# A conv, attention and expert-FFN kernel: score tiles of the coming pair in rounds 2 to 13 instead of 5 to 13

## The chip, the cores and the metric

The kernel runs on one core of one Trainium2 chip. The metric is the device time of one execution in microseconds, taken as the median of several executions. TensorE (PE) multiplies matrices, VectorE (DVE), ScalarE (ACT) and GpSimd (POOL) work on elements, and SyncE (SP) issues most of the transfers between DRAM and on-chip memory. Each engine runs its own list of instructions in the order in which they were written, and they wait for each other by semaphores.

## The reference

Thirty-two images of 256 channels and 14 x 14 = 196 positions go through a spectral filter with a 1x1 convolution, an attention layer and a layer of experts:

```python
f = rfft(x over channels) * wfilt ; d = irfft(f)
x = x + gelu(einsum('btchw,oc->btohw', d, conv_w) + conv_b)
t = tokens(x)                                   # 32 x 196 tokens of 256
q, k, v = split(ln(t) @ w_qkv + b_qkv)          # 16 heads of 16
q, k = layernorm(q) * q_scale + q_bias, layernorm(k) * k_scale + k_bias
t = t + softmax(q @ k.T / sqrt(16)) @ v @ w_proj + b_proj
scores = softmax(ln(t) @ gate_w.T); top-2 of 8 experts
t = t + sum(weight_e * ffn_e(ln(t))) + ffn_shared(ln(t))
```

The softmax over keys needs each query's largest score. How that maximum is made is what the change is about.

## The kernel before

Two images make a pair of 392 tokens; there are 16 pairs. `attention` runs a software pipeline over the pairs, and behind it `experts` runs the routed experts tile by tile. The function `schedule` writes the pipeline's order once, and each of the five engines calls it with its own functions. An `iteration(j, u)`, called a turn here, belongs to pair 2j + u and has 16 rounds. In each round TensorE makes one set of scores of the turn's own pair, in SC[0] (`rounds`), ScalarE takes the exponentials, and TensorE multiplies those of the round before with V. Into these rounds other work is laid:

- the front of the pair after the next: transforms, convolution, norms, queries and keys, in stages 0 to 8 by `HALF_AT` and `STAGE_AT`; stage 8 is in the tail, behind round 15;
- the back of the pair before (`post`): in round 2 TensorE turns the finished tokens (L1066), in round 3 it makes the router's logits (L1072);
- the shared expert of an earlier pair: its tokens are turned in rounds 0 and 2 (`turns`, L1168), the first half is a burst in round 4 (`slices`, L1189), the second half is in the rounds of `RESULT_AT` (`results`, L1202). It begins in the third turn;
- the maxima of the coming pair (`tile`): for each of 16 score tiles TensorE makes the scores in SC[1] (L1093, which is also the line of the turn's own scores; in the trace a tile reads `SC<-KS,QS`, the turn's own scores `SC<-QS,KS`) and VectorE takes the largest over the keys (L866). There is one SC[1], so each tile waits for the maximum of the one before. In round 14 `centre` turns the maxima and sends them to the stack QS, for the next turn.

The tables at the top say which rounds get which work. `TILES_AT[r]` lists the tiles of round r. Within a round, the first tile of the list stands ahead of the front's work, or, in a round of `RESULT_AT`, behind it and ahead of the result; a second tile stands behind both.

The stacks QS and KS of a pair are filled by `front` on SyncE in stage 8: HI and LO, the pair's queries and keys as two half-precision parts, are written to DRAM (L390, L391), and when that is done twelve reads of 98 KB bring them back in the layout that the scores need (L401, six for QS, then six for KS). Tile 0 of the pair waits on TensorE for all twelve:

```python
if s == 0:
    pe.wait_ge(stack_in[u], 12 * 16 * (j + 1))
    if not (isinstance(a, int) and a == 0):
        pe.wait_ge(mt_evac, a)
else:
    pe.wait_ge(mx_done, STEPS * a + s)
```

The stage 8 of a pair is in the tail of a turn, and its tiles are in the next turn. Fifteen turns have tiles; those of the first pair are made before the first turn, by `FIRST_TILES`.

Of the kernel before, what the change touches and what calls it, by code (L numbers as in the profile page):

```python
# [37 lines left out]
STAGE_AT = (1, 4, 5, 7, 9, 11, 13, 14)  # L38
BURST = 4
TILES_IN_BURST = {}  # L40
TILES_AT = [()] * 5 + [(0,), (1, 2), (3,), (4, 5), (6, 7), (8, 9), (10, 11), (12, 13), (14, 15)] + [()] * 2
FIRST_TILES = {2: (0, 1), 3: (2, 3), 4: (4, 5, 6), 5: (7, 8, 9), 6: (10, 11, 12), 7: (13, 14, 15)}
LOAD_AT, HIGH_AT, LOW_AT, STORE_AT = (0, 4, 8, 11), (6, 9, 11, 13), (7, 10, 12, 14), (8, 10, 12, 15)
RESULT_AT = {6: 0, 7: 1, 8: 2, 9: 3, 11: 4, 12: 5, 13: 6, 15: 7}
# [67 lines left out]
def attention(nc, keep, entry_d, ws_d, rows_t, x, filt, cst, conv_wT, conv_b, wqkT, bqk, qk_sb, wv, bv, wp, bp,  # L112
# [3 lines left out]
    with ctx:  # L116
# [139 lines left out]
        def schedule(eng, front, rounds, tile, centre, tail, post, shared_weights, turns, slices, results,  # L256
# [9 lines left out]
            def iteration(j, u, ahead=2):  # L266
# [3 lines left out]
                for r in range(STEPS):  # L270
# [3 lines left out]
                    if not (isinstance(j, int) and 2 * j + u == 0):  # L274
                        post(r, c + 1, ahead == 2)
                    tiles = TILES_AT[r] if ahead >= 1 else ()
                    if not r in RESULT_AT:
# [1278 lines left out]
```

## Time and profile before

| | us |
|---|---|
| median of 3 executions | 2059.79 |
| lowest and highest | 2059.73, 2061.41 |
| the profiled execution, its time | 2053.59 |
| the profiled execution, its span | 2051.8 |
| start up to the first turn (0 to 145) | TensorE busy 80.99 of 145 |
| the turns (145 to 1310) | TensorE busy 1010.43 of 1165 |
| the last two pairs' rest and the way to the experts (1310 to 1467) | TensorE busy 119.50 of 157 |
| the experts (1467 to the end) | TensorE busy 573.05 of 584.8 |

The trace's times count from the start of the span. A timeline merges equal instructions that follow each other; its columns are the start, the length of the merged group, the engine, the line, the operation, what it writes and reads, the count, and in brackets the idle time of the engine just before and what ended it. Matmuls of 32-bit operands are recorded as two each.

### The profile page before, as it was taken

The page shows a single profiled execution, that of the slowest core. Times are in us where ns is not written, and L with a number is a line of the kernel's source. Part 1 is how long each engine was busy: PE and PEld are TensorE (multiplying, and loading weights), DVE is VectorE, ACT ScalarE, POOL GpSimd, SP SyncE. Part 2 cuts the span into 40 slices and gives each one's busy share as a digit, 9 for nine tenths or more (in the row PEclk, how much of TensorE's full clock was granted, in tenths as well). Part 3 has the DMA queues.
Part 4 walks back from the last instruction along what each step waited for, and adds up shares of the span by engine and source line. Part 5 has one row for each costly group of instructions (what it writes and reads, how often), then busy time and mean ns, then how long its engine had stood idle before and what let it go on. Part 6 is the DMA issues. An engine that isn't in the chain of part 4 may idle for free. (4 is left out here: it accounts for less than half of the span.)

```text
span 2051.8 us, 44500 instructions
## 1 busy us (share of the span) xinstructions
PE 1784.0 (87%) x14280; PEld 1222.8 (60%) x14280; DVE 1218.3 (59%) x2874; ACT 916.7 (45%) x1526; POOL 851.8 (42%) x947
## 2 busy tenths in 40 slices
PE   4657789899889888888889988886899999999997
PEld 2223345455445445454555555555799989989996
DVE  1344657657657566565576576453566666666665
ACT  1224445545545545545545444542344444444443
POOL 1211132532532533523424523452455555555554
PEclk7768899999999999999999998998999999999999
DMA  3304322332432322323314314216532323222222
GB/s 116 79 18 93 86 64 73 90 77 69 90 81 65 86 70 69 91 64 77 94 48 95 73 50 86 55 29 241 178 51 44 50 49 46 49 49 46 49 49 41
DMA packets 125996, 150.12 MB, mean 73 GB/s; under 512 B 18958, under 2 KB 105026, under 8 KB 125504
## 3 DMA queue, kind: packets, MB, share of 16 engines
q1 hardware_dynamic: 99808, 117.50, 22.0%
q0 software_dynamic: 25792, 29.87, 9.0%
q8 instruction: 79, 1.29, 0.3%
q10 hardware_dynamic: 288, 1.22, 0.2%
q14 instruction: 29, 0.24, 0.0%
HBM read 90.79 MB, written 58.19 MB: 73 GB/s over the span
## 5 line engine op out<-in xcount | busy, mean ns | idle before, releaser
L686 ACT ACTIVATE PR<-SC 98x784 f32<-98x784 f32 x256 | 210.8, 823 | 412.9 <-PE SC L1093 404.2
L1300 ACT ACTIVATE H<-hp,B1E 128x256 f32<-128x256 f32 x448 | 212.3, 474 | 337.7 <-PE hp L1437 337.0
L866 DVE TENSOR_REDUCE MX<-SC 98x4 f32<-98x784 f32 x256 | 249.2, 974 | 105.5 <-PE SC L1093 105.1
L1437 PE MATMUL hp<-XT,W1H 128*128 128x256 f16 x1792 | 298.9, 274 | 1.9 <-SPq L1285 1.9
L1437 PE MATMUL hp<-XT,W1L 128*128 128x256 f16 x896 | 245.4, 274 | 0.0
L1447 PE MATMUL yp<-W2H,HH 128*128 x896 | 245.1, 274 | 0.0
L1447 PE MATMUL yp<-W2L,HH 128*128 x896 | 245.0, 273 | 0.0
L1447 PE MATMUL yp<-W2H,HL 128*128 x896 | 245.0, 273 | 0.0
L1336 DVE TENSOR_TENSOR HL<-H,HH 128x256 f16<-128x256 f32 x448 | 191.3, 427 | 15.5
L1397 POOL DMA_INDIRECT out<-Y,DEST x112 | 183.5, 1638 | 31.7 <-issue 17.5
L517 POOL TENSOR_TENSOR LO<-QC,HI 128x784 f16<-128x784 f32 x32 | 58.3, 1821 | 320.2 <-DVE HI L858 320.2
L1437 PEld LDWEIGHTS hp<-XT,W1H 128*128 x1792 | 176.1, 98 | 23.2 <-issue 2.1
L1093 PE MATMUL SC<-KS,QS 48*98 48x196 f16 x1024 | 97.8, 271 | 79.0 <-DVE MX L866 76.9
L1202 PE MATMUL AV<-S2H,HHS 128*98 128x256 f16 x512 | 145.9, 285 | 5.9 <-DVE HLS L952 3.0
L1133 PE MATMUL AV<-PR,V 98*32 98x196 f32 x2048 | 143.0, 352 | 8.8 <-ACT PR L686 8.8
L1093 PEld LDWEIGHTS SC<-KS,QS 48*98 48x98 f16 x1024 | 43.7, 122 | 173.5 <-DVE MX L866 103.4
L1341 DVE SCALAR_TENSOR_TENSOR Y<-yp,B2E 128x256 f32<-128x256 f32 x112 | 42.4, 420 | 176.2 <-PE yp L1447 176.2
L530 POOL TENSOR_TENSOR XR<-XNT,XR 98x1024 f16<-98x1024 f32 x16 | 34.1, 2129 | 263.8 <-DVE XR L812 263.8
L1189 PE MATMUL F<-XC,S1H 128*128 128x392 f16 x512 | 131.0, 338 | 13.3 <-ACT RQ L634 11.3
L553 POOL DMA_INDIRECT entry_d<-ENTRY,SLOT x128 | 125.0, 976 | 40.4 <-issue 40.4
L1202 PE MATMUL AV<-S2L,HHS 128*98 128x256 f16 x512 | 141.4, 276 | 0.0
L1202 PE MATMUL AV<-S2H,HLS 128*98 128x256 f16 x512 | 141.4, 276 | 0.0
(181 smaller groups left out, 3696.9 us busy)
## 6 DMA issues: line engine op xcount, KB each, us to landing
WC<-in_w SPq DMA_DIRECT2D x64, 256.0 KB, 4.5
FL<-in_filt SPq DMA_DIRECT2D x16, 588.0 KB, 7.3
QS<-split_d SPq DMA_DIRECT2D x96, 98.0 KB, 4.0
KS<-split_d SPq DMA_DIRECT2D x96, 98.0 KB, 5.1
ws_d<-WCH_H SPq DMA_DIRECT2D x64, 128.0 KB, 1.8
ws_d<-WCH_L SPq DMA_DIRECT2D x64, 128.0 KB, 1.9
X<-in_x SPq DMA_DIRECT2D x16, 392.0 KB, 6.3
split_d<-HI SPq DMA_DIRECT2D x16, 392.0 KB, 3.4
```

Of the source, the lines that this page charges most:

```text
L553: nc.gpsimd.indirect_dma_start(entry_d, bass.IndirectOffsetOnAxis(ap=SLOT[:, k:k + 1], axis=0), ENTRY[:, c, i, 1:3], None).then_inc(sent, 16)
L686: nc.scalar.activation(PR[s % 3].rearrange("p h i n -> p h (i n)"), SC[0][0:TT, :, 0:NT], ACT.Exp, scale=HD ** -0.5).then_inc(ex_done, 1)
L866: nc.vector.tensor_reduce(MX[:, 0:2, 2 * pp:2 * pp + 2, combo], SC[1][0:TT, :, 0:NT].rearrange("p h (i n) -> p h i n", i=2), AX.X, ALU.max ...
L1093: mm = nc.tensor.matmul(slot[0:TT, hh, i * HW:(i + 1) * HW], lhs[r, pair0 + i, at:at + TT], rhs[r, pair0 + i, width:width + HW], start=Tru ...
L1133: mm = nc.tensor.matmul(AV[32 * h:32 * h + 32, 0, quad % 2 * HW:(quad % 2 + 1) * HW], V[u][:, 2 * img + kt, 4 * quad + h, :], PR[p % 3][:, ...
L1189: mm = nc.tensor.matmul(F[:, f % 2, 0:NT], w[:, at], XT[:, x, :], start=(k == 0 and w is S1H and x == k), stop=(k == CT - 1 and w is S1L))
L1202: mm = nc.tensor.matmul(AV[0:TT, 1, t % 2 * C:(t % 2 + 1) * C], h[:, f, t * TT:(t + 1) * TT], w[:, f * C:(f + 1) * C], start=(f == 0 and h ...
L1300: nc.scalar.activation(H[f % 4][:], hp[f % 4][:, 0:SLOTS], ACT.Gelu, bias=bias[:, f:f + 1], scale=1.0 / WSCALE).then_inc(gelu_done, 1)
L1336: nc.vector.tensor_tensor(HL[:, f, :], H[f % 4][:], HH[:, f, :], ALU.subtract).then_inc(hl_done, 1)
L1397: nc.gpsimd.indirect_dma_start(out, bass.IndirectOffsetOnAxis(ap=DEST[:, u, s:s + 1], axis=0), Y[u][:, s, :], None, compute_op=ALU.add).th ...
L1437: mm = nc.tensor.matmul(hp[f % 4][:, 0:SLOTS], w[:, at], XT[:, x, :], start=(k == 0 and w is w1h and x == k), stop=(k == CT - 1 and w is w1l))
L1447: mm = nc.tensor.matmul(yp[s][:, 0:C], h[:, f, s * P:(s + 1) * P], w[:, at], start=(f == 0 and h is HH and w is w2h), stop=(f == FT - 1 an ...
```

## The change

One table is replaced; nothing else in the file differs.

```diff
-TILES_AT = [()] * 5 + [(0,), (1, 2), (3,), (4, 5), (6, 7), (8, 9), (10, 11), (12, 13), (14, 15)] + [()] * 2
+TILES_AT = [(), (), (0,), (1,), (), (2,), (3, 4), (5,), (6, 7), (8,), (9, 10), (11,), (12, 13), (14, 15)] + [()] * 2
```

Tiles 0 and 1 now stand in rounds 2 and 3, ahead of the burst of round 4. Round 5 has tile 2. Two tiles stand in rounds 6, 8, 10, 12 and 13; rounds 9 and 11 have one. TensorE and VectorE get another order; those of ScalarE, GpSimd and SyncE are the same row by row.

On TensorE, rounds 2 and 3 of the fourth turn. `XR` turned is the shared expert's, `F<-K,T` the token transposes, `F<-GC,T` the logits, `F<-G,M` the convolution, `SC<-KS,QS` a tile:

```order
 L1168 MATMUL AV<-IDH,XR 98x128 x8
 L1066 MATMUL F<-K,T 98x128 x8
+L1093 MATMUL SC<-KS,QS 98x196 x4
 L1093 MATMUL SC<-QS,KS 98x196 x4
 L1133 MATMUL AV<-PR,V 32x196 x4
 L1072 MATMUL F<-GC,T 98x8 x8
+L1093 MATMUL SC<-KS,QS 98x196 x4
 L997 MATMUL F<-G,M 128x392 x2
 L1093 MATMUL SC<-QS,KS 98x196 x4
```

Tile 0 has come in between the token transposes and round 3's scores, and tile 1 behind the logits.

On TensorE at the end of round 9 of the same turn (`AV<-S2..` is a result of the shared expert):

```order
 L1202 MATMUL AV<-S2L,HHS 98x256
 L1202 MATMUL AV<-S2H,HLS 98x256
-L1093 MATMUL SC<-KS,QS 98x196 x4
 L1093 MATMUL SC<-QS,KS 98x196 x4
 L1133 MATMUL AV<-PR,V 32x196 x4
```

The round's second tile, behind its result, is gone; round 10's scores follow the result. Round 11 has the same difference.

On VectorE between rounds 1 and 4 (L832 and L833 are the last steps of the spectral filter, L885 and L887 the copy of round 4):

```order
 L832 TENSOR_TENSOR G<-G,RQ 128x392
 L833 TENSOR_TENSOR G<-G,RQ 128x392
+L866 TENSOR_REDUCE MX<-SC 98x2x2 x2
 L885 STREAM_SHUFFLE OS<-AV 128x392
 L887 COPY OC<-AV 128x392
```

The maxima of tiles 0 and 1 stand behind the filter and ahead of the copy.

## Rows read from the trace of the kernel before

**Rows 1.** The page's first line: busy time, share of the span, instructions.

```profile
PE 1784.0 (87%) x14280; PEld 1222.8 (60%) x14280; DVE 1218.3 (59%) x2874; ACT 916.7 (45%) x1526; POOL 851.8 (42%) x947
```

**Rows 2.** TensorE's timeline, rounds 2 to 5 of one turn.

```profile
686.26 1.08 PE L1066 MATMUL F<-K,T 128*98 128x128 f32 x8 [0.95 <-DVE RQ L830]
...
688.58 2.63 PE L1072 MATMUL F<-GC,T 128*98 128x8 f32 x16 [0.47 <-ACT TR L598]
691.07 2.96 PE L997 MATMUL F<-G,M 128*128 128x392 f32 x4
693.96 0.56 PE L1093 MATMUL SC<-QS,KS 49*98 49x196 f16 x4
694.45 0.88 PE L1133 MATMUL AV<-PR,V 98*32 98x196 f32 x8
...
697.94 0.51 PE L1189 MATMUL F<-XC,S1H 128*128 128x392 f16 x2 [0.92 <-ACT RQ L634]
...
706.77 0.37 PE L1093 MATMUL SC<-KS,QS 48*98 48x196 f16 x4
```

**Rows 3.** TensorE's timeline, rounds 0 to 3 of the turn before that.

```profile
602.66 0.29 PE L1168 MATMUL AV<-IDH,XR 98*128 98x98 f16 x3 [2.71 <-issue]
602.88 2.40 PE L997 MATMUL F<-X,K 128*128 128x392 f32 x4
...
610.45 1.08 PE L1066 MATMUL F<-K,T 128*98 128x128 f32 x8 [0.95 <-DVE RQ L830]
...
611.76 0.54 PE L1133 MATMUL AV<-PR,V 98*32 98x196 f32 x8
612.78 1.55 PE L1072 MATMUL F<-GC,T 128*98 128x8 f32 x16 [0.48 <-ACT TR L598]
614.18 1.56 PE L997 MATMUL F<-G,M 128*128 128x392 f32 x4
```

**Rows 4.** SyncE's DMA queue, the KS issues at the start of four turns.

```profile
159.62 3.27 SPq L401 DMA_DIRECT2D KS<-split_d  x6
...
607.41 3.90 SPq L401 DMA_DIRECT2D KS<-split_d  x6
...
687.36 2.80 SPq L401 DMA_DIRECT2D KS<-split_d  x6
...
1238.05 2.80 SPq L401 DMA_DIRECT2D KS<-split_d  x6
```

**Rows 5.** The tile KS from 686.9 to 690.5: issue to landing.

```profile
DMA to landing us min/median/max: 4.9/5.5/6.7
```

**Rows 6.** TensorE's timeline, rounds 2 to 5 of the second turn.

```profile
228.64 1.05 PE L1066 MATMUL F<-K,T 128*98 128x128 f32 x8 [1.33 <-DVE RQ L830]
...
238.98 0.37 PE L1093 MATMUL SC<-KS,QS 48*98 48x196 f16 x4 [2.16 <-DMA KS<-split_d]
```

**Rows 7.** The tile KS from 400 to 1300: issue to landing.

```profile
DMA to landing us min/median/max: 4.6/5.5/7.6
```

**Rows 8.** TensorE's timeline, round 2 of the first and of the last turn with tiles.

```profile
162.12 0.88 PE L1133 MATMUL AV<-PR,V 98*32 98x196 f32 x8
...
1233.57 1.72 PE L1066 MATMUL F<-K,T 128*98 128x128 f32 x8
```

**Rows 9.** TensorE's groups by form, 400 to 1300: busy, mean ns, idle before.

```profile
L1093 PE MATMUL SC<-KS,QS 48*98 48x196 f16 x760 | 70.9, 265 | 39.5 <-DVE MX L866 39.5
...
L1072 PE MATMUL F<-GC,T 128*98 128x8 f32 x192 | 21.0, 245 | 5.1 <-ACT TR L598 4.8 <-issue 0.3
```

**Rows 10.** TensorE's timeline, the first tile of round 10 in one turn.

```profile
648.60 0.37 PE L1093 MATMUL SC<-KS,QS 48*98 48x196 f16 x4 [0.51 <-DVE MX L866]
```

**Rows 11.** Busy time by stretch; the third number from the right is the granted clock.

```profile
687.34:696.40 9.06, 8.60 (x48) 5.19 (x48) 0.86 (x3) 3.56 (x4) 4.12 (x5) 0.62 1.04 176
```

**Rows 12.** TensorE's timeline, the convolution of round 3 in two turns.

```profile
456.10 2.37 PE L997 MATMUL F<-G,M 128*128 128x392 f32 x4
...
1162.53 2.24 PE L997 MATMUL F<-G,M 128*128 128x392 f32 x4
```

## The prediction

> **What bounds the kernel now.** I read the page's first line, then TensorE's timeline through one pair, then the issues of the DMA queue beside it, then the grouped waits. TensorE is busy 87% of the span, VectorE 59%, ScalarE 45% [rows 1]. A pair's turn takes about 76 us: the token transposes of round 2 start at 610.45 in one turn and at 686.26 in the next [rows 2, 3]. TensorE works strictly along this row, so a gap opened in it is paid, unless the work behind the gap has waits of its own that end independently. The question is therefore when the operands of a score tile are in SBUF. They are the stacks QS and KS; they come from HI and LO of the coming pair by a write to DRAM and twelve reads, issued by SyncE after the last step of the turn before.
>
> In the turn that I follow the six KS reads, the last of the twelve, are issued from 687.36 to 690.16 [rows 4], the last one at 689.7, and the longest needs 6.7 us to land [rows 5]: the stack is complete at 696.4. TensorE comes to the old place of tile 0 at 706.77, ten microseconds later, since the burst of the shared expert (from 697.94) lies between. Before that stand, in round 2, the token transposes (686.26 and 1.08 us, so to 687.3) and then round 3 [rows 2]. The new place of tile 0 is right behind those transposes. The stack is 9.1 us late for it.
>
> **The tile in round 2.** Tile 0 waits for all twelve reads. The same wait is in the trace once: in the second turn, which has no burst, TensorE stood 2.16 us before the tile of round 5 until KS landed, to 238.98 [rows 6], and none of its later work ran in that time. So I take for each of the fifteen turns with tiles the landing of the stack, less the end of what stands ahead of the new place.
> Seven turns have their landing in the trace. They give 9.2 (the second turn: 238.9 less the end of its transposes, 228.64 + 1.05 [rows 6]), 8.8, 9.9, 9.1 (the turn followed above), 9.1, 8.1 and 9.1, in sum 63.3.
> The other eight have none in the records. There I add to the end of the KS issues 5.5 us, the mean of the seven. For the turn of 607.41 that is 607.41 + 3.90 + 5.5 = 616.8 [rows 4] against 610.45 + 1.08 = 611.5 [rows 3]: 5.3. The eight are 5.4 (the first turn, without transposes: 159.62 + 3.27 + 5.5 against 162.12 + 0.88 [rows 4, 8]), 9.8, 10.3, 5.3, 4.4, 6.3, 9.8 and 11.0 (the last turn: 1238.05 + 2.80 + 5.5 against 1233.57 + 1.72 [rows 4, 8]), in sum 62.3.
> Together **125.6 us**. Bounds: single KS reads land in 4.6 to 7.6 us [rows 7]; with these ends for the last one of the eight turns the sum is 10 less or 14 more.
> Does the landing move? What makes it (the key norms, HI, LO, the writes, the reads) stands ahead of the tile in every queue, and the orders of ScalarE, GpSimd and SyncE are the same before and after. So against round 2 it stays where it is, and the wait comes again in each turn.
> Behind the waiting tile stand on TensorE round 3's scores and products, the router's logits, the convolution and the burst; ScalarE's exponentials and gelu and VectorE's casts wait for those. On VectorE the maximum of tile 0 waits too; behind it is the copy of round 4, which waits for TensorE anyway.
>
> **What ends independently behind it.** The logits wait 0.47 us for the copy of the turned tokens [rows 2]; that copy will run under the stall. Grouped, it is 4.8 us in twelve turns [rows 9], so 0.4 x 14 = **5.6 us come back**, and the 2.16 of the second turn, **2.2**. The 0.92 us ahead of the burst [rows 2] is a round trip through gelu that starts from TensorE's own convolution: it stays.
>
> **The two double rounds that go.** A round with two tiles costs a wait where VectorE still holds SC[1]: 39.5 us ahead of tiles in twelve turns, 3.3 a turn [rows 9]. Rounds 9 and 11 lose their second tile. What follows the second tile of round 9, the first of round 10, waits 0.51 us [rows 10]; round 11's is followed by none. So I take 0.51 x 14 = **7.1 us** as gain; nothing and 14 us (one a turn) are the bounds, since the five double rounds that stay keep the rest. The sixteen tiles' own matmuls and maxima are the same.
>
> **The clock.** Behind 2.71 us of idle time, at 602.88, a transform takes 2.40 us, where the like of it takes 1.56 [rows 3]: the lower level of 1.2 GHz. Between 687.34 and 696.40, behind transposes and waits, the granted clock was 0.62 [rows 11]. A stall of 4 to 11 us will leave TensorE there when the tile starts. Slow against fast, from the tile to the first half of the convolution: three sets of scores 0.56 - 0.37, products 0.88 - 0.54, logits 2.63 - 1.55, convolution 2.96 - 1.56 [rows 2, 3], that is 0.57 + 0.34 + 1.08 + 1.40 = 3.4 us, in 14 turns 47.5. Of this the kernel before pays some: five turns have a slow convolution at this place, the first at 456.10 with 2.37, the last at 1162.53 with 2.24 [rows 12], with what is slow around them about 9 us in all. Net **38.5 us**. Bounds: 1.6 a turn, which is what followed the 2.71 us (0.84 in the transform, 0.53 in the round behind it, 0.2 in the second half), gives 13; a slow round 4 and second half as well, 5.3 a turn, give 65.
> The Trainium skill (TensorE: Matmul & The Clock Gate, "What's actually happening") advises to budget the clock's ramp under one per cent of a span, here an estimate of 20.5 us; further down the page ("HAM oscillation") it tells of a loop that waits for a DMA in each turn and starts slow each time. The trace of before has no such wait in every turn and can't tell the two apart. By the budget the sum would end 18 us lower, at 2191.
>
> **Sum.** 125.6 - 2.2 - 5.6 - 7.1 + 38.5 = 149.2 us. The profiled execution took 2053.59 us (its span 2051.8), the median of the three runs is 2059.79. The terms come from the profiled one; as differences I add them to the median: **2209 us**.
>
> **Rivals.**
> A. *The stall with a cheap clock.* TensorE is back at its upper level as soon as behind 602.66. Price: 13 in place of 38.5, so 2184, and with the low stalls and the high gain 2167. For it: save for the logits the work behind the stall is dense. Against it: in the turn at 687 the clock stayed low through logits and convolution [rows 2].
> B. *Half absorbed.* TensorE's small waits behind the stall turn out to be slack that closes when its partners get 9 us of lead: 3.3 ahead of tiles and 0.92 ahead of the burst, with all the turn's rest perhaps 6 us, 84 in 14 turns: 2125. Against it: each of them ends with VectorE or ScalarE work that itself waits for TensorE.
> C. *Slow through the burst.* If the clock is still low there, the 8.8 us from 697.94 to 706.77 grow at the ratio of the logits, 2.63 to 1.55, by 6 us a turn: 84 more, 2293.
> D. *Not slower: the tile doesn't wait.* It decides whether the stack lands before the transposes of round 2 end, or TensorE lets round 3 pass the waiting tile. Then only the double rounds count, 0.5 to 1 us a turn: 2046 to 2053. For it: landing times differ by 3 us [rows 7]. Against it: 696.4 stands against 687.3, and nothing ran past the wait that ended at 238.98 [rows 6].
>
> **How the numbers follow.** The forecast, stall and slow clock, 0.55; A 0.24; B 0.10; C 0.05; D 0.06. The forecast by its bounds: 125.6 - 10 - 7.8 - 14 + 38.5 = 132 and 125.6 + 14 - 7.8 + 65 = 197, so 2192 to 2257. The range is 2150 to 2257: it holds the forecast, A, and the upper part of B, and leaves out the rest of B, C and D. A measurement of this kernel can tell about 0.2%, 4 us, from no change. Only D isn't slower: faster by more than that 0.04, the same 0.02, slower 0.94.
>
> **What would show it.** In the trace after: ahead of the tile of round 2 an idle time of 4 to 11 us in each of fifteen turns, ended by the DMA of KS, near 125 us in the grouped waits in place of 2.2; behind it the logits near 2.6 and the convolution near 2.9 us, and no wait of the logits for the copy; the idle time ahead of tiles for VectorE down by 6 to 12; the expert stage as long as before. I am wrong if that idle time is under 60 us in all, if a turn gets shorter elsewhere by over 3 us, or if the convolution behind the stall takes 1.56.

## The result, and the profile after

The changed kernel takes 2201.02 us (median of four runs, 2192.70 to 2209.22) against 2059.76 us before in the same job: a ratio of 1.0694, 95% interval 1.0657 to 1.0731. That is 141.3 us slower. The profiled execution took 2204.02 us with a span of 2202.2 us and a granted clock of 0.908, where before it was 0.947; its span is 150.4 us longer than the profiled one of before.

The first line of the page, which answers to [rows 1]:

```profile
PE 1825.5 (83%) x14280; PEld 1250.0 (57%) x14280; DVE 1220.1 (55%) x2874; ACT 917.2 (42%) x1526; POOL 851.2 (39%) x947
```

VectorE, ScalarE and GpSimd did the work of before in the time of before. TensorE ran as many instructions and was busy 41.5 us longer. The rest of the 150 us is idle time of TensorE. The grouped waits of TensorE over the whole run (us in total, times, longest):

```profile
PE SC L1093 <- DMA KS<-split_d: 122.0, 15, 11.5
...
PE SC L1093 <- DVE MX L866: 63.5, 63, 4.6
```

The wait for the stack (the last of KS's reads) comes in each of the fifteen turns with tiles, 4.4 to 11.5 us long; before, it was in one turn, with 2.2 us. Here is one turn, which answers to [rows 2] (TensorE's timeline from round 2 to the first half of the burst: start, us, operation, idle time before it in brackets):

```profile
754.75 1.08 PE L1066 MATMUL F<-K,T 128*98 128x128 f32 x8 [0.95 <-DVE RQ L830]
763.83 0.56 PE L1093 MATMUL SC<-KS,QS 48*98 48x196 f16 x4 [8.00 <-DMA KS<-split_d]
...
764.65 0.88 PE L1133 MATMUL AV<-PR,V 98*32 98x196 f32 x8
765.46 2.83 PE L1072 MATMUL F<-GC,T 128*98 128x8 f32 x16
768.22 0.56 PE L1093 MATMUL SC<-KS,QS 48*98 48x196 f16 x4
768.71 2.98 PE L997 MATMUL F<-G,M 128*128 128x392 f32 x4
...
772.55 1.58 PE L997 MATMUL F<-G,M 128*128 128x392 f32 x4
...
775.06 0.51 PE L1189 MATMUL F<-XC,S1H 128*128 128x392 f16 x2 [0.93 <-ACT RQ L634]
```

The tile stands right behind the transposes and waits 8.00 us. Everything behind it up to the convolution runs at the time of the lower level: the logits take 2.83 us and the first half of the convolution 2.98, where 1.55 and 1.56 are their fast times [rows 3]. The second half is fast again (1.58), and the 0.93 us ahead of the burst is what it was [rows 2]. The granted clock of the wait and of what follows it (busy time by stretch; the third number from the right):

```profile
755.83:763.83 8.00, 0.01 (x2) 0.00 (x2) 0.00 (x0) 1.01 (x1) 4.12 (x5) 0.66 1.11 166
763.83:775.06 11.23, 10.30 (x56) 6.00 (x57) 4.18 (x9) 3.66 (x6) 0.00 (x0) 0.64 0.27 104
```

The other side of the wait is SyncE's queue of the same turn, which answers to [rows 4]:

```profile
748.64 0.38 SPq L390 DMA_DIRECT2D split_d<-HI  x1
749.08 0.50 SPq L391 DMA_DIRECT2D split_d<-LO  x1
...
753.03 2.72 SPq L401 DMA_DIRECT2D QS<-split_d  x6
755.79 2.79 SPq L401 DMA_DIRECT2D KS<-split_d  x6
```

The reads still land 4.6 to 5.6 us after their issue, as in [rows 5]. SyncE issues the KS reads 1.04 us after the transposes begin; before, it was 1.10 us in the turn of [rows 2, 4]. So against round 2 the landing has hardly moved.

To place the difference, take the stretch of the fifteen turns, 145 to 1310 us before and 145 to 1460 us after. By its groups there TensorE is busy 41.9 us longer and idle 106.7 us longer, 148.6 in sum. TensorE's groups by form there (busy, mean ns | idle time before them), first before:

```profile
L1093 PE MATMUL SC<-KS,QS 48*98 48x196 f16 x960 | 90.5, 268 | 61.8 <-DVE MX L866 59.6 <-DMA KS<-split_d 2.2
...
L997 PE MATMUL F<-G,M 128*128 128x392 f32 x112 | 50.5, 578 | 0.8 <-DVE G L833 0.8
...
L1072 PE MATMUL F<-GC,T 128*98 128x8 f32 x240 | 25.7, 243 | 6.1 <-ACT TR L598 5.4 <-issue 0.7
```

and after, which also answers to [rows 9]:

```profile
L1093 PE MATMUL SC<-KS,QS 48*98 48x196 f16 x960 | 95.4, 280 | 169.2 <-DMA KS<-split_d 122.0 <-DVE MX L866 46.3
...
L997 PE MATMUL F<-G,M 128*128 128x392 f32 x112 | 66.8, 737 | 0.0
...
L1072 PE MATMUL F<-GC,T 128*98 128x8 f32 x240 | 41.2, 307 | 0.3 <-ACT TR L598 0.3
```

The sum of the prediction, term by term:

| term, us | forecast | measured in the turns |
|---|---|---|
| tile of round 2 waits for the stack | +125.6 | +122.0 |
| the second turn's old wait | -2.2 | -2.2 |
| logits' wait for the copy | -5.6 | -5.8 (6.1 to 0.3) |
| tiles' waits for VectorE | -7.1 | -13.3 (59.6 to 46.3) |
| TensorE's matmuls take longer | +38.5 | +41.9 |
| small waits elsewhere | 0 | +6 |
| sum | 149.2 | 148.6 |

The 145 us ahead of the turns and the expert stage behind them (585 us) are as long as before.

### The profile page after: what moved, and what is told of

Its sections match the earlier page's. It is cut to its first block and busy times, and to the rows that moved or that the text cites. A ratio compares the mean times of both kernels' runs of the same rounds, so it can differ in the third digit from the quotient of the medians.

```text
span 2202.2 us, 44500 instructions
## 1 busy us (share of the span) xinstructions
PE 1825.5 (83%) x14280; PEld 1250.0 (57%) x14280; DVE 1220.1 (55%) x2874; ACT 917.2 (42%) x1526; POOL 851.2 (39%) x947
## 5 line engine op out<-in xcount | busy, mean ns | idle before, releaser
L1093 PE MATMUL SC<-KS,QS 48*98 48x196 f16 x1024 | 102.7, 283 | 186.3 <-DMA KS<-split_d 122.0
L1336 DVE TENSOR_TENSOR HL<-H,HH 128x256 f16<-128x256 f32 x448 | 191.3, 427 | 15.5
L1133 PE MATMUL AV<-PR,V 98*32 98x196 f32 x2048 | 149.4, 366 | 9.0 <-ACT PR L686 9.0
L1189 PE MATMUL F<-XC,S1H 128*128 128x392 f16 x512 | 132.1, 341 | 13.2 <-ACT RQ L634 11.1
L505 POOL TENSOR_TENSOR T<-X,RQ 128x784 f32<-128x784 f32 (+1 forms) x16 | 29.5, 1845 | 267.5 <-ACT RQ L634 203.5
```

The source lines that it names most:

```text
L1093: mm = nc.tensor.matmul(slot[0:TT, hh, i * HW:(i + 1) * HW], lhs[r, pair0 + i, at:at + TT], rhs[r, pair0 + i, width:width + HW], start=Tru ...
L1133: mm = nc.tensor.matmul(AV[32 * h:32 * h + 32, 0, quad % 2 * HW:(quad % 2 + 1) * HW], V[u][:, 2 * img + kt, 4 * quad + h, :], PR[p % 3][:, ...
L1189: mm = nc.tensor.matmul(F[:, f % 2, 0:NT], w[:, at], XT[:, x, :], start=(k == 0 and w is S1H and x == k), stop=(k == CT - 1 and w is S1L))
L1336: nc.vector.tensor_tensor(HL[:, f, :], H[f % 4][:], HH[:, f, :], ALU.subtract).then_inc(hl_done, 1)
```

## The experiments

The theory: the tile of round 2 stands ahead of its stack's landing, so TensorE idles there in each turn, and then runs its next work at the lower clock; the tiles' new order itself saves some waits for VectorE. The rivals: the order costs time by itself; or the slow matmuls have another cause than the idle time. Each ratio is against the kernel before, run in the same job, with a 95% interval.

### The wait alone

The kernel before, its tiles where they were; only a wait of TensorE for the stack is added in round 2, behind the token transposes and ahead of round 3's scores.

```diff
+                    if r == 2 and ahead >= 1:
+                        early(*mid)
...
+                     early=lambda j, u: pe.wait_ge(stack_in[u], 12 * 16 * (j + 1)))
```

> The kernel before with its own table of tiles; TensorE only waits, behind the token transposes of round 2, until the coming pair's stack has landed. No tile, no matmul and no maximum is moved. Theory (the time is the wait for the stack, with the slow clock behind it): 120 us of idle time at that wait, some 40 us more TensorE busy time, the copy's wait at the logits gone (-5), the double rounds kept: 2205 to 2230 us, some 10 above the changed kernel. Rival (the new order of tiles and maxima on TensorE and VectorE makes the time): as before, 2060 us.

Measured: 2213.89 us, 1.0744 (1.0701 to 1.0787). The grouped waits of TensorE:

```profile
PE SC L1095 <- DMA KS<-split_d: 128.3, 15, 11.4
...
PE SC L1095 <- DVE MX L868: 76.8, 92, 4.6
```

The wait alone, with no tile moved, costs as much as the whole change and a little more. The tiles' waits for VectorE stay (76.8 over the whole run; it was 76.9), and the logits take 41.2 us and the convolution 67.1, as after the change. So the early wait by itself brings both the idle time and the slow matmuls.

### The order alone

The kernel after, in whose first two tiles of a pair the stack of the other buffer is read, which has long been there; the wait for the pair's own stack stands ahead of tile 2. Tiles 0 and 1 of all pairs but the first so compute scores of another pair's tokens.

```diff
-                if s == 0:
+                if s == (0 if first else 2):
                     pe.wait_ge(stack_in[u], 12 * 16 * (j + 1))
...
+                v = u if first or s > 1 else 1 - u
+                scores(SC[1], QS[v], KS[v], 2 * pp, combo * TT, combo // 2 * HW, STACK, s_done)
```

> The changed kernel in its order, but tiles 0 and 1 of a pair read the stack of the turn's own pair, which landed a turn earlier; tile 2 in round 5 is the first to wait for the coming pair's stack. (So two of a pair's sixteen maxima belong to other scores, at the same cost.) Theory: no wait in round 2, the clock as before, and only the two double rounds less remain: 2046 to 2055 us, idle time ahead of tiles for VectorE down by some 13 us as in the changed kernel. Rival (order, not data): 2190 to 2205 us.

Measured: 2037.57 us (2028.65 to 2045.70), 0.9891 (0.9854 to 0.9929). The tiles of the coming pair in TensorE's groups, 140 to 1290 us:

```profile
L1093 PE MATMUL SC<-KS,QS 48*98 48x196 f16 x960 | 91.0, 269 | 51.0 <-DVE MX L866 47.5 <-DMA KS<-split_d 2.5
```

Without the wait the new order is faster than the old one: the order costs nothing, which refutes that rival. It gains more than was expected. In the turns, from the first to the last of the copies of the turned maxima in round 14, 1141.1 us became 1128.8; the tiles' waits for VectorE alone fell by 12.1 us (59.6 to 47.5). The rest of the median's 23.5 us is placed in part only. In the profiled execution the part ahead of the turns was 7 us shorter, which the edit doesn't touch. And the granted clock of the whole execution differs: in the mean it is 0.9475 over these six and 0.942 over the seventeen of the kernel before. Among those seventeen alone, the longest (2076.56 us) was granted 0.933 and the shortest (2049.78 us) 0.948. Whether the new order is what raised the clock was not shown.

### Matmuls in the wait

If the slow logits and convolution come from the idle time, TensorE kept busy there should run them fast. The kernel after, with nine matmuls of 384 columns put ahead of the tile's wait; their result is overwritten.

```diff
-                    pe.wait_ge(stack_in[u], 12 * 16 * (j + 1))
                     if not (isinstance(a, int) and a == 0):
                         pe.wait_ge(mt_evac, a)
+                        for _ in range(9):
+                            nc.tensor.matmul(SC[1][:, 0, 0:3 * P], K[:, MEAN, :], K[:, 0:3, :].rearrange("p i n -> p (i n)"),
+                                             start=True, stop=True)
+                    pe.wait_ge(stack_in[u], 12 * 16 * (j + 1))
```

> The changed kernel with nine matmuls more ahead of tile 0's wait (constants times constants, 384 columns, into the score buffer that tile 0 then overwrites; 7 us at the upper clock level). Theory (some 40 us of the loss is the slow clock behind the stall): logits back at 1.55 and the convolution at 1.56 us, 38 us gained, 12 us lost where the nine outlast a stall of 4 to 6 us in four or five turns: 2165 to 2185 us. Rival (the clock costs nothing, since the slow stretch is filled by waiting anyway): 2200 to 2215 us.

Measured: 2205.07 us, 1.0701 (1.0658 to 1.0744), as after the change: the expectation missed, and the time lies in the range of its rival. TensorE's timeline at round 2 of a turn:

```profile
568.45 5.97 PE L1104 MATMUL SC<-K 128*128 128x384 f32 x18
...
579.67 0.56 PE L1093 MATMUL SC<-KS,QS 48*98 48x196 f16 x4 [5.25 <-DMA KS<-split_d]
...
581.30 2.83 PE L1072 MATMUL F<-GC,T 128*98 128x8 f32 x16
...
584.55 2.98 PE L997 MATMUL F<-G,M 128*128 128x392 f32 x4
```

The nine took 5.97 us and left 5.25 us idle; in fourteen turns together 53.5 us stayed, 2.2 to 5.7 in a turn. Behind such a remainder the logits were as slow as behind 8 us (40.7 us over the turns, 41.2 after the change), and the convolution nearly so (64.7, 66.8). The run thus doesn't separate the two reasons; it shows that filling half of the wait gives little back of the clock: without the nine, TensorE is busy 1903.9 - 89.8 = 1814.1 us, 11.4 less than after the change. Fourteen matmuls filled most of it:

```diff
-                        for _ in range(9):
+                        for _ in range(14):
```

> The changed kernel with fourteen matmuls of constants ahead of tile 0's wait, 9.3 us at the upper clock level by the 5.97 us that nine took, about as long as the stalls of 8 to 11 us; they go into the score buffer that tile 0 then overwrites. Theory (the changed kernel loses 42 us of TensorE time to the clock behind the stall, and an idle rest of over 2 us was enough to bring it down with nine): logits back at 1.55 us and the convolution at 1.56, 40 us gained, up to 15 lost in turns with stalls of 4 to 6 us: 2160 to 2180 us. Rival (the slow clock does not decide the length of a turn): 2200 to 2215 us.

Measured: 2187.83 us (2166.36 to 2193.13), 1.0609 (1.0531 to 1.0686). The time missed the expectation. TensorE's groups, 150 to 1440 us, one turn of its timeline, and its busy time in two stretches of that turn (the granted clock is the third number from the right):

```profile
L1104 PE MATMUL SC<-K 128*128 128x384 f32 x420 | 138.5, 488 | 0.0
...
L1093 PE MATMUL SC<-KS,QS 48*98 48x196 f16 x960 | 92.4, 272 | 60.1 <-DVE MX L866 45.7 <-DMA KS<-split_d 13.3
...
L997 PE MATMUL F<-G,M 128*128 128x392 f32 x112 | 55.8, 630 | 0.0
...
L1072 PE MATMUL F<-GC,T 128*98 128x8 f32 x240 | 26.5, 247 | 0.0
```

```profile
836.31 9.20 PE L1104 MATMUL SC<-K 128*128 128x384 f32 x28
845.61 0.37 PE L1093 MATMUL SC<-KS,QS 48*98 48x196 f16 x4
...
846.55 1.55 PE L1072 MATMUL F<-GC,T 128*98 128x8 f32 x16
...
848.33 2.79 PE L997 MATMUL F<-G,M 128*128 128x392 f32 x4
```

```profile
836.31:845.61 9.30, 9.20 (x31) 5.15 (x29) 0.11 (x1) 1.01 (x1) 3.82 (x4) 1.00 1.03 169
845.61:852.00 6.39, 6.39 (x52) 3.55 (x52) 1.95 (x2) 1.17 (x2) 0.00 (x0) 0.73 0.44 168
```

With little or no gap ahead of the tile, the logits are back at 26.5 us (25.7 before, 41.2 after) and the convolution at 55.8 (50.5, 66.8). TensorE's busy time without the added matmuls is 1931.4 - 138.5 = 1792.9 us, where 1825.5 stands after the change and 1784.0 before: 32.6 of the 41.5 us are gone with most of the idle time. So the idle time is what makes most of the matmuls behind it slow. It isn't all: in the turn shown TensorE is busy through the whole second stretch, and yet the clock fell there to 0.73 and the first half of the convolution took 2.79 us. It is slow in seven of the fourteen turns that have one, and only two of these had over 2 us of the wait left; the logits are slow only in the three turns with 2.3 to 3.7 us left. Why the clock falls without a gap stays open.

The total gained 13 us only, since the added matmuls outlast the wait: 138.5 + 13.3 = 151.8 us stand where 122.0 were idle, 29.8 more, which nearly uses up the 32.6. The other 10 us are smaller waits, which were not placed.

### A tile later, or a stack sooner

If the price is the distance between the tile and the landing, it falls as the tile goes back, or as the stack comes sooner. First the tiles of rounds 2 and 3 in rounds 3 and 4:

```diff
-TILES_AT = [(), (), (0,), (1,), (), (2,), (3, 4), (5,), (6, 7), (8,), (9, 10), (11,), (12, 13), (14, 15)] + [()] * 2
+TILES_AT = [(), (), (), (0,), (1,), (2,), (3, 4), (5,), (6, 7), (8,), (9, 10), (11,), (12, 13), (14, 15)] + [()] * 2
```

> The changed kernel with tiles 0 and 1 one round later, in rounds 3 and 4 (tile 0 behind the logits); the rounds from 5 on as in the changed kernel. Theory (the stack's landing is fixed against the transposes, and what stands ahead of the tile hides that much of the wait): scores, products and logits of round 3 take 2.6 us, so the waits go from 122 to some 85 us; logits fast and still waiting for their copy, convolution slow: 2145 to 2175 us. Rival (the wait has one price wherever it is ahead of the burst): 2195 to 2210 us.

Measured: 2168.52 us, 1.0555 (1.0489 to 1.0622), both as expected. The grouped waits, and one turn of TensorE's timeline:

```profile
PE SC L1093 <- DMA KS<-split_d: 85.8, 15, 8.6
```

```profile
736.76 1.08 PE L1066 MATMUL F<-K,T 128*98 128x128 f32 x8 [0.95 <-DVE RQ L830]
...
739.08 1.55 PE L1072 MATMUL F<-GC,T 128*98 128x8 f32 x16 [0.46 <-ACT TR L598]
...
746.70 0.56 PE L1093 MATMUL SC<-KS,QS 48*98 48x196 f16 x4 [6.08 <-DMA KS<-split_d]
747.20 2.98 PE L997 MATMUL F<-G,M 128*128 128x392 f32 x4
```

The logits now stand ahead of the wait and are fast, with their wait for the copy back; the convolution, behind it, is slow. The slow stretch follows the wait.

Then the tile one round later still, with six double rounds:

```diff
+TILES_AT = [(), (), (), (), (0,), (1,), (2, 3), (4,), (5, 6), (7,), (8, 9), (10, 11), (12, 13), (14, 15)] + [()] * 2
```

> Tile 0 in round 4, ahead of the second half of the convolution and of the burst, tile 1 in round 5, six rounds with two tiles (round 9 has one). Theory (fixed landing, the work ahead hides it): between the place in round 3, where the waits were 85.8 us, and this one lie half the convolution, scores and products, 2.3 us in a turn: 50 to 58 us of waits, 20 to 35 us of slow clock, 10 us gained in rounds 9 and 10: 2105 to 2140 us. Rival (anything ahead of the burst costs what round 3 costs, or the burst behind it takes the wait up): 2160 to 2175, or 2055 to 2070 us.

Measured: 2126.83 us, 1.0322 (1.0272 to 1.0372), as expected, with 47.6 us of waits in eleven turns (longest 7.8), just under the 50 to 58 expected. The burst (L1189), now nearer to the wait, took some 13 us longer than after the change (201.3 us, 188.1 for as many matmuls).

And the stack sooner: the write to DRAM is split, so that the queries' halves are written and read back while VectorE and GpSimd still work on the keys' halves.

```diff
+                    for i, (dst, t0, parts) in enumerate(((QS, 0, (0, 1, 0)), (KS, 2, (0, 0, 1)))):
+                        half, written = count(2 * a + 1 + i), count(64 * j + 32 + 32 * i)
...
+                            sp.dma_start(split_d[u, n, t0:t0 + 2].rearrange("t p n -> p t n"),
+                                         v[:, t0:t0 + 2, :]).then_inc(split_out[u], 16)
```

> The changed kernel in which SyncE writes HI and LO in two halves: the queries as soon as they are ready, then the six QS reads, then the keys and the six KS reads (four writes of half the size in place of two; the semaphore counts follow). Theory (the stack lands earlier by the 2.7 us of the QS issues and a shorter write, some 4 to 6 us, and the tile's wait shrinks by as much): waits of 0 to 5 us, 40 us in all, less of the slow clock: 2085 to 2130 us. Rival (the DMA engines are full at that time, so that the last read lands when it did): 2190 to 2205 us.

Measured: 2151.56 us, 1.0465 (1.0399 to 1.0530); the waits are 73.0 us in fourteen turns. It gains some 50 us on the change as it was, but less than expected: the expectation missed. SyncE's queue in one turn:

```profile
725.34 2.70 SPq L404 DMA_DIRECT2D QS<-split_d  x6
728.73 0.38 SPq L394 DMA_DIRECT2D split_d<-HI  x1
729.14 0.47 SPq L394 DMA_DIRECT2D split_d<-LO  x1
...
732.72 2.69 SPq L404 DMA_DIRECT2D KS<-split_d  x6
```

From the issue of the last write to the issue of the first KS read there are 732.72 - 729.14 = 3.58 us, where after the change the first QS read follows 753.03 - 749.08 = 3.95 us behind it. Over the turns it is 3.5 to 5.1 us, where 3.8 to 5.5 were. The queries' half goes faster: its last write was issued at 722.47, 2.87 us ahead of the first QS read, and 2.7 to 3.2 in all turns but the first. The keys' half is written right behind the six QS reads; whether these hold it up was not tested. What the split saves is mainly the six QS reads, which no longer stand between: some 3 us a turn. Both together (the split, and the tiles in rounds 3 and 4):

> The halves written apart as in the run before, and tiles 0 and 1 in rounds 3 and 4. Theory: the stack has landed by then in most turns, waits under 15 us in all, two double rounds less: 2040 to 2065 us, at or below the kernel before. Rival (landing unmoved): 2145 to 2175 us.

Measured: 2106.23 us (2092.36 to 2120.95), 1.0256 (1.0195 to 1.0316), with 30.2 us of waits in eleven turns, longest 6.2. Slower than expected, with twice the waits expected: the split saves less than was assumed, and the convolution (61.8 us in the turns) still stands 11.3 us above that of before.

These runs side by side, by medians of the same job; the extra time is against the kernel before:

| tile 0 in | waits for the stack, us | extra time, us | extra less waits |
|---|---|---|---|
| round 2, the change | 122.0 | 141.3 | 19.3 |
| round 3 | 85.8 | 111.2 | 25.4 |
| round 2, write split | 73.0 | 94.3 | 21.3 |
| round 4 | 47.6 | 67.6 | 20.0 |
| round 3, write split | 30.2 | 48.9 | 18.7 |

The extra time goes down with the waits at about one to one, and 19 to 25 us stay in each row. The slower matmuls, less what the new order saves, would make such a rest; row by row the two were not told apart. In the profiled executions TensorE is busy 41.5, 27.2, 39.9, 38.3 and 18.2 us longer than before, in the order of the table: the price of the clock doesn't simply follow the waits. The waits are those of one profiled execution each, the times are medians.

### Versions without the early wait

The new order gains where its wait isn't met, so three kernels look for a later place for the first tiles that thins out the later rounds all the same. First the burst of the shared expert, which had no tiles (the numbers are the burst's step and the tile):

```diff
-TILES_IN_BURST = {}
-TILES_AT = [()] * 5 + [(0,), (1, 2), (3,), (4, 5), (6, 7), (8, 9), (10, 11), (12, 13), (14, 15)] + [()] * 2
+TILES_IN_BURST = {2: 0, 6: 1}
+TILES_AT = [()] * 5 + [(2,), (3, 4), (5,), (6, 7), (8,), (9, 10), (11,), (12, 13), (14, 15)] + [()] * 2
```

> The kernel before with tiles 0 and 1 inside the burst of round 4, behind its third and seventh slice, so behind the landing of the stack; the later rounds as in the changed kernel, with five double rounds. Theory: no wait for the stack (in the turn at 687 it lands at 696.4, the third slice ends at about 701), two double rounds less: 2046 to 2055 us. Rival (the maxima delay VectorE's casts in the burst by 0.97 us each, and with them GpSimd's half of them and the results of round 6): 2060 to 2075 us.

Measured, in twelve runs: 2067.51 us (2059.12 to 2076.43), 1.0039 (1.0010 to 1.0068): the expectation missed. A variant with the two tiles nearer to the start of the burst, `TILES_IN_BURST = {1: 0, 4: 1}`:

> As the run with tiles 0 and 1 in the burst, but behind its second and fifth slice in place of the third and seventh. Theory (in that run the maximum behind the seventh slice delayed the last cast and with it the start of round 6; VectorE has 0.5 us free per slice, so a maximum early in the burst is caught up): 2040 to 2055 us, under the kernel before by the 0.7 us a turn of the two double rounds. Rival (what that run lost was the clock, not the cast): 2058 to 2070 us.

Measured, in twelve runs: 2070.70 us (2057.15 to 2078.39), 1.0045 (1.0016 to 1.0075): here too the gain failed to come; the time lies 0.7 us above the range of the rival. Busy time in the stretch of the turns (length, then TensorE's busy time; the granted clock is the third number from the right), for before, tiles in the burst, and the variant:

```profile
145.00:1310.00 1165.00, 1010.43 (x7608) 572.71 (x7607) 726.05 (x1350) 580.39 (x921) 428.35 (x376) 0.95 0.32 76
```

```profile
145.00:1317.00 1172.00, 1022.80 (x7621) 577.09 (x7621) 735.01 (x1350) 578.47 (x923) 430.06 (x380) 0.95 0.32 75
```

```profile
145.00:1327.00 1182.00, 1030.97 (x7614) 577.91 (x7613) 741.35 (x1350) 579.35 (x922) 424.60 (x376) 0.94 0.32 75
```

The waits for VectorE fell as in the change, to 46.3 and 47.7 us. But the place in the burst is not behind the landing in every turn: the waits for the stack are 6.1 and 7.5 us, where 2.2 were. All of TensorE's idle time in the stretch (its length less the busy time) fell by 5.4 and 3.5 us only, and its busy time rose by 12.4 and 20.5 us with the same instructions. One profiled execution of each can't tell how much of that rise belongs to the order, as executions of one kernel differ in it too. Over all executions the granted clock is 0.9385 and 0.938 in the mean, where it is 0.942 in the kernel before. Why it is lower there was not settled.

The last version keeps the seven double rounds and puts them elsewhere: one already in round 5, a single tile in rounds 7 and 9.

```diff
-TILES_AT = [()] * 5 + [(0,), (1, 2), (3,), (4, 5), (6, 7), (8, 9), (10, 11), (12, 13), (14, 15)] + [()] * 2
+TILES_AT = [()] * 5 + [(0, 1), (2, 3), (4,), (5, 6), (7,), (8, 9), (10, 11), (12, 13), (14, 15)] + [()] * 2
```

> The kernel before with one second tile moved from round 9 to round 5: seven double rounds as before, the first tile still behind the burst, so no tile nearer to the landing of the stack. Theory: the 0.51 and 0.20 us ahead of round 10's tiles go (0.7 a turn, 10 us in all), and the second tile of round 5 costs nothing new, since round 6 waits for VectorE's router steps anyway (1.62 us): 2045 to 2056 us. Rival (as in the two runs with tiles in the burst, the waits go but slow stretches of the clock take the gain): 2058 to 2070 us.

Measured, in twelve runs: 2044.42 us (2036.76 to 2054.90), 0.9922 (0.9893 to 0.9950). This beats both kernels, by 16 us the one before (by the ratio). TensorE's timeline from round 6 in one turn, first of the kernel before:

```profile
634.11 0.37 PE L1093 MATMUL SC<-KS,QS 48*98 48x196 f16 x4 [1.62 <-DVE MX L866]
...
650.68 0.37 PE L1093 MATMUL SC<-KS,QS 48*98 48x196 f16 x4 [0.20 <-DVE MX L866]
```

and of this one:

```profile
633.35 0.37 PE L1093 MATMUL SC<-KS,QS 48*98 48x196 f16 x4 [1.07 <-DVE MX L866]
...
635.96 0.37 PE L1093 MATMUL SC<-KS,QS 48*98 48x196 f16 x4 [0.80 <-DVE MX L866]
...
644.52 0.37 PE L1093 MATMUL SC<-KS,QS 48*98 48x196 f16 x4 [0.27 <-DVE MX L866]
...
649.70 0.37 PE L1093 MATMUL SC<-KS,QS 48*98 48x196 f16 x4
...
651.66 0.37 PE L1093 MATMUL SC<-KS,QS 48*98 48x196 f16 x4
```

Round 10 has no wait left, where 0.51 [rows 10] and 0.20 were; round 6 waits 1.07 and 0.80, in sum a little more than its 1.62. Over the run the tiles' waits for VectorE are 70.6 us in 82 places, where 76.9 in 92 places were before, and the turn's own scores wait 13.0 us for the exponentials, where it was 19.0. These are 12 us of the 16, but the profiled execution doesn't show them as a gain: at 2053.75 us it is among the longest of its twelve and as long as the profiled one of before, with TensorE busy 9.4 us longer. Over all executions the granted clock is 0.946 in the mean, where 0.942 was.

## Why the prediction held, and where it missed

The forecast was 2209 us, and the median is 2201.02, within the range of 2150 to 2257. Against the medians' difference of 141.3 us the sum of 149.2 is 8 us too long; the turns of the two profiled executions, by their groups, give 148.6.

**The tile in round 2** was forecast to wait 125.6 us in fifteen turns and waited 122.0. The working from the landing less the end of the transposes held turn by turn to within 2 us: 5.4 forecast and 4.75 measured in the first turn, 11.0 and 11.5 in the last. The stack did not move against round 2, as argued. The wait put back alone shows that this term, and not the order, makes the kernel slower.

**What ends independently behind it** held: the 2.2 us of the second turn went into the new wait, and the logits' wait fell by 5.8 us where 5.6 was forecast. The wait ahead of the burst stayed at 0.93.

**The two double rounds that go** is the step whose size missed. The forecast was 7.1 us and the waits fell by 13.3, though within the bounds of nothing and 14. The step read "What follows the second tile of round 9, the first of round 10, waits 0.51 us" and counted only that. In the turn of [rows 10] the second tile of round 10 waited 0.20 us too, and both are gone after the change: in the twelve turns from the third to the fourteenth the waits fell from 35.1 to 26.6 us, by 0.71 in each. The other 4.8 us lie in the first two turns (17.3 to 13.5) and the last (7.2 to 6.2), where the rounds hold less other work and the waits are longer; the forecast had used one turn's wait for fourteen. The forecast of "down by 6 to 12" is therefore just passed. The experiment with the order alone shows the same saving (12.1 us) without the early wait, so it belongs to the thinner rounds and not to the lead that the wait gives VectorE.

**The clock** was forecast at 38.5 us net and came to 41.9. By part: the logits 15.5 (15.1 forecast), the convolution 16.3 (19.6), the scores 9.6 for both forms (8.0), the products 6.7 (4.8), in sum 48.1 for 47.5. For what the kernel before pays already, 9 was taken off; the trace has 6.2 less in other groups, of which the largest are the product with WQK (4.0 less) and that with QSQ (3.1). As a cause, the idle time is shown for most of this: the wait alone brought as much, and filling it took 32.6 us back. It isn't shown for all, as the convolution was slow in some turns without a gap. Beside the forecast stood a figure of the Trainium skill (TensorE: Matmul & The Clock Gate, "What's actually happening"): the clock's ramp, which it tells of a kernel's first matmuls, is under one per cent of a typical kernel span, here an estimate of at most 20.5 us. This kernel, with a wait in fifteen turns, goes beyond it: 41.9 us of 2051.8 is 2.0%, and the measurement decides. What the same page of the Trainium skill tells under "HAM oscillation", a loop that waits for a DMA in each turn and starts slow each time, is what this trace shows, with the logits at 2.83 us behind the wait.

**What the sum left out** are small waits elsewhere, 6 us in all, such as 2.4 us ahead of the transform with WV, which has ScalarE's squares as its releaser and had none before. The misses on the two sides (6.2 and 3.6 us down, 3.4 and 6 up) nearly cancel, so the sum is closer than its terms, and that is luck.

**The rivals.** A, a cheap clock, falls: the logits and the convolution were slow in nearly all turns, and filling most of the gap gave 32.6 us of TensorE's time back. B, half absorbed, falls: of the waits that it named, those for VectorE gave 13 us and the one ahead of the burst nothing. C, slow through the burst, falls: the burst's matmuls (L1189) take 335 and 334 ns in the mean, where they took 336 and 335; it appeared only with the tile in round 4, and there with some 13 us in place of 84. D, the tile doesn't wait, falls with the 122.0 us. Its price had been set at 7 to 14 us of gain, and the order without the wait gained 23.5 in the median.

## What to carry to other kernels

Before moving work ahead on the engine that sets the time, find when its operands land and what stands there on that engine; a tile put ahead of its data costs the whole distance in each turn, plus the slow matmuls behind each gap. Filling half of such a gap gave little of the clock back here, and filling nearly all of it gave most. A place behind the landing doesn't open the gap, and there the same idea, one double round moved from round 9 to round 5, gained 0.8%. After a change that only removes waits, look at TensorE's busy time as well, and at the granted clock of several executions: in two versions here the waits fell and the time did not.

## What was not expected of the hardware

- Behind waits of 2.2 to 5.7 us the logits took 2.83 us and the convolution 2.98, the times that stand behind 8 us too, and the logits were fast again behind waits of up to 1.4 us. Five runs with 30 to 122 us of waits all kept 19 to 25 us beside them.
- The clock also fell without a gap: with fourteen added matmuls TensorE was busy all the time from 845.61 to 852.00, the granted clock was 0.73 there, and the convolution took 2.79 us.
- Two halves of one write to DRAM, of the same size, took differently long until they could be read back: 2.87 us for the queries' and 3.58 for the keys', which is written right behind six reads; the whole took 3.95.
- The granted clock of whole executions differs within one kernel, and the time with it: 2049.78 us at 0.948 and 2076.56 at 0.933 for the kernel before, in one job. So of TensorE's extra time with tiles in the burst (+12.4 and +20.5 us, one execution each) the order's share stays open, as does the gain of the order alone that the waits don't explain.
